# Multi-head attention between two expert layers: queries placed by transfers within SBUF, values multiplied in runs of three steps

### What does this kernel compute?

```python
q_C = (c_Q @ W_UQ.T)            # 128 per head
q_R = rope(c_Q @ W_QR.T, pos)   # 64 per head
q = concatenate([q_C, q_R]); k = concatenate([k_C, k_R])
scores = clip(einsum('bhqd,bhkd->bhqk', q, k), -80, 80)
weights = softmax(where(causal, scores, -inf) / sqrt(192))
out = einsum('bhqk,bhkd->bhqd', weights, v) @ W_O.T
```

### Which lines change?

The array of queries holds high and low parts in one tensor. The latent rows of both heads are split into high and low parts together, from PSUM, and so are the rotary rows, after one sum of 128 partitions. Eight transfers within SBUF per pair, issued by SyncE, put the parts where the scores read them. The values of three steps are multiplied in every third slot. Units, products, splits and the sums of the probabilities move to other slots. Lines that only rename are cut.

```diff
-            [("q_hi", [P, 2, 2, S], F32R), ("q_lo", [P, 2, 2, S], F32R),
-
-             ("qu", [P, 4, HALF], F32), ("kt", [P, 2, HALF], F32), ("rc", [P, HALF], F32), ("rs", [P, HALF], F32)])
+            [("q", [P, 2, 2, 2, S], F32R),
+
+             ("latent", [P, 2, HALF], F32R), ("turned", [P, 2, HALF], F32R), ("kt", [P, 2, HALF], F32), ("rc", [P, HALF], F32), ("rs", [P, HALF], F32)])
...
-        pair_ps = [ps[3][:, 1, :], ps[3][:, 0, :], ps[3][:, 1, :],
-                   ps[3][:, 0, :], ps[3][:, 0, :], ps[3][:, 1, :]]
+        pair_ps = [ps[3][:, 0, :], ps[3][:, 0, :], ps[3][:, 1, :],
+                   ps[3][:, 1, :], ps[3][:, 1, :], ps[3][:, 0, :]]
...
+            def place(p, half, par):
+
+                w = slice(half * HALF, (half + 1) * HALF)
+                sp.wait_ge(turned_lo, 2 * p + half + 1)
+                for h in range(2):
+                    sp.dma_start(q[DL:P, :, par, h, w].bitcast(F32),
+                                 turned[(1 - h) * DL:(2 - h) * DL, :, :].bitcast(F32)
+                                 ).then_inc(placed[half], 16)
+                sp.wait_ge(latent_lo, 2 * p + half + 1)
+                for h in range(2):
+                    sp.dma_start(q[0:DL, :, par, h, w].bitcast(F32),
+                                 latent[h * DL:(h + 1) * DL, :, :].bitcast(F32)).then_inc(placed[half], 16)
+
+            def slot(p, par, s, more):
+                if more and s in (5, 10):
+                    place(p + 1, s // 10, 1 - par)
+
+            place(0, 0, 0)
+            place(0, 1, 0)
+            pairs(sp, slot)
...
-                pe.wait_ge(ql_done, 2)
+                pe.wait_ge(placed[0], 64)
...
                 def slot(p, par, s, more):
                     first = type(p) is int and p == 0
                     q = NS * p + s
-                    if more and s == 1:
-                        pe.wait_ge(qs_done, 2 * p + 2)
-                        unit(0, 1 - par, pair_ps[0])
                     if s + 2 < NS or more:
                         if s + 2 == NS:
-                            pe.wait_ge(ql_done, 4 * p + 6)
+                            pe.wait_ge(placed[0], 64 * p + 128)
                         if s + 2 == KB:
-                            pe.wait_ge(ql_done, 4 * p + 4)
+                            pe.wait_ge(placed[1], 64 * p + 64)
                         if first and s + 2 == 2 * KB:
                             pe.wait_ge(klo_ready, 2)
                         pe.wait_ge(exp_done, q + 1)
                         scores((s + 2) % NS, par if s + 2 < NS else 1 - par)
 
-                    if s % 2:
-                        if s > 1:
-                            values_when_ready(p, s - 2, first, more)
-                        elif not first:
-                            values_when_ready(p - 1, NS - 1, False, more)
-                        values_when_ready(p, s - 1, first, more)
+                    if s == 0 and not first:
+                        for t in range(NS - 3, NS):
+                            values_when_ready(p - 1, t, False, more)
+                    if s % 3 == 0 and s > 0:
+                        for t in range(s - 3, s):
+                            values_when_ready(p, t, first, more)
                     if s == 3 and not first:
                         pe.wait_ge(add_done, added(p - 1, NS - 1))
                         pe.wait_ge(o_taken, 2 * p)
                         sums(1, sums_ps[1])
                     if more and s == 0:
                         pe.wait_ge(staged, p + 2)
-                        pe.wait_ge(qn_done, 4 * p + 4)
-                        if first:
-                            pe.wait_ge(qc_done, 2)
+                        pe.wait_ge(qs_done, 2 * p + 2)
                         unit(1, 1 - par, pair_ps[1])
-                    if more and s == 2:
-                        pe.wait_ge(qn_done, 4 * p + 6)
+                    if more and s == 1:
+                        pe.wait_ge(latent_lo, 2 * p + 2)
                         unit(2, 1 - par, pair_ps[2])
+                    if more and s == 3:
+                        pe.wait_ge(qc_done, 2 * p + 3)
+                        unit(0, 1 - par, pair_ps[0])
                     if more and s == 4:
-                        pe.wait_ge(qc_done, 2 * p + 3)
+                        pe.wait_ge(qs_done, 2 * p + 3)
                         unit(4, 1 - par, pair_ps[4])
-                    if more and s == 6:
-                        pe.wait_ge(qs_done, 2 * p + 3)
+                    if more and s == 7:
+                        pe.wait_ge(latent_lo, 2 * p + 3)
                         unit(5, 1 - par, pair_ps[5])
                     if more and s == 8:
                         pe.wait_ge(qc_done, 2 * p + 4)
                         unit(3, 1 - par, pair_ps[3])
-                    if s == 7:
+                    if s == 9:
                         pe.wait_ge(add_done, added(p, KB - 1))
                         pe.wait_ge(o_taken, 2 * p + 1)
                         sums(0, sums_ps[0])
 
                 pairs(pe, slot)
-                values_when_ready(NP - 1, NS - 1, False, False)
+                for t in range(NS - 3, NS):
+                    values_when_ready(NP - 1, t, False, False)
...
+                def latent_high(p, half, out):
+
+                    sc.wait_ge(unit_done, 6 * p + 3 * half + 3)
+                    if half == 1 or type(p) is not int or p > 0:
+                        sc.wait_ge(placed[1 - half], 64 * p + 64 * half)
+                    nc.scalar.copy(latent[:, 0, :], out).then_inc(latent_hi, 1)
+
+                def turned_high(p, half):
+                    sc.wait_ge(turned_done, 2 * p + half + 1)
+                    if half == 1 or type(p) is not int or p > 0:
+                        sc.wait_ge(placed[1 - half], 64 * p + 64 * half)
+                    nc.scalar.copy(turned[:, 0, :], rc[:]).then_inc(turned_hi, 1)
...
-                    if more and s == 1:
-                        nope(p + 1, 0, pair_ps[0])
-                    if more and s in (4, 10):
-                        j = 0 if s == 4 else 2
-                        high(4 * p + 4 + j, j, 1 - par)
-                        high(4 * p + 5 + j, j + 1, 1 - par)
-                    if more and s == 9:
-                        nope(p + 1, 1, pair_ps[3])
-                    if s == 5:
+                    if more and s in (3, 9):
+                        turned_high(p + 1, s // 9)
+                    if more and s in (4, 9):
+                        latent_high(p + 1, s // 9, pair_ps[0 if s == 4 else 3])
+                    if s == 7:
                         take(p, 0)
...
                 def rotary(p, half):
 
                     ve.wait_ge(qc_done, 2 * p + half + 1)
                     ve.wait_ge(qs_done, 2 * p + half + 1)
-                    for h in range(2):
-                        if type(p) is not int or p > 0:
-                            ve.wait_ge(ql_done, 4 * p + 2 * half + h - 3)
-                        w = slice((1 - h) * DL, (2 - h) * DL)
-                        nc.vector.tensor_tensor(qu[DL:P, 2 * half + h, :], rc[w, :], rs[w, :], ALU.add
-                                                ).then_inc(qr_done, 1)
-
-                def query_low(u, j, par):
-                    ve.wait_ge(qh_done, u + 1)
-                    h, c = j % 2, j // 2 * HALF
-                    nc.vector.tensor_tensor(q_lo[:, par, h, c:c + HALF], qu[:, j, :],
-                                            q_hi[:, par, h, c:c + HALF].bitcast(F32), ALU.subtract
-                                            ).then_inc(ql_done, 1)
+                    nc.vector.tensor_tensor(rc[:], rc[:], rs[:], ALU.add).then_inc(turned_done, 1)
+
+                def turned_low(p, half):
+                    ve.wait_ge(turned_hi, 2 * p + half + 1)
+                    nc.vector.tensor_tensor(turned[:, 1, :], rc[:], turned[:, 0, :].bitcast(F32), ALU.subtract
+                                            ).then_inc(turned_lo, 1)
+
+                def latent_low(p, half, out):
+                    ve.wait_ge(latent_hi, 2 * p + half + 1)
+                    nc.vector.tensor_tensor(latent[:, 1, :], out, latent[:, 0, :].bitcast(F32), ALU.subtract
+                                            ).then_inc(latent_lo, 1)
...
                 def slot(p, par, s, more):
                     first = type(p) is int and p == 0
+                    if first and s == 1:
+                        turned_low(0, 1)
                     clip(NS * p + s, s)
                     if first and s == 0:
                         with_cos(0, 1, first_pair_ps)
                         with_sin(0, 1, first_pair_ps)
                         rotary(0, 1)
-                    if first and s == 1:
-                        query_low(2, 2, 0)
-                        query_low(3, 3, 0)
+                        latent_low(0, 1, first_pair_ps[3])
                     if s == 4 and not first:
                         turn(2 * p - 1, sums_ps[1])
```

(74 more changed lines are left out.)

### What did one profiled run look like?

One profiled execution on the slowest core, in us unless ns is written; L12 is line 12 of the kernel. 1 busy time (PEld: TensorE's weight loads), 2 busy tenths in 40 slices (PEclk: granted clock), 3 DMA queues, 4 the chain that ended last, 5 costly groups with the idle time before them and its releaser, 6 DMA issues.

```text
span 517.9 us, 8881 instructions
## 1 busy us (share of the span) xinstructions
PE 494.8 (96%) x2832; PEld 379.2 (73%) x2832; DVE 453.8 (88%) x964; ACT 243.3 (47%) x388; POOL 87.8 (17%) x80
## 2 busy tenths in 40 slices
PE   5999999998889999999999999999999999999996
PEld 4888999997566665656665666655588988999995
DVE  6579899999789989999999999999756689899987
ACT  3363444444657464656465565554401263444441
POOL 1144335381021000000000000000000034335310
PEclk9799999999899999999999999999999899999999
DMA  8922111000000000000000000000220002111002
GB/s 281 420 67 62 56 41 41 0 2 1 0 1 1 2 0 2 1 0 0 0 0 0 0 0 0 0 0 3 82 61 22 1 10 61 54 41 41 0 1 82
DMA packets 9097, 18.56 MB, mean 36 GB/s; under 512 B 1136, under 2 KB 3184, under 8 KB 8944
## 3 DMA queue, kind: packets, MB, share of 16 engines
q1 hardware_dynamic: 8064, 17.17, 10.0%
q10 hardware_dynamic: 1008, 1.07, 0.7%
HBM read 17.19 MB, written 1.05 MB: 35 GB/s over the span
## 4 chain that ended last, share of the span: by engine, by line
PE 57%; DVE 28%; issue 9%; ACT 3%; DVEq 2%; DMA 1%; SPq 0%; ACTq 0%
PE ps L238 15%; PE ps L240 14%; PE ps L239 14%; PE ps L656 5%; DVE psum_acc L1139 5%; PE ps L545 4%; DVE qu L1098 3%; DVE q_lo L1104 3%; DVE x L982 3%; DVE pr L1118 2%; PE ps L526 2%; PE ps L553 2%; DVE pr L1114 2%; DVE psum_acc L1136 1%; DVE m_lo L988 1%
## 5 line engine op out<-in xcount | busy, mean ns | idle before, releaser
L786 ACT ACTIVATE pr<-ps 128x1024 f32<-128x1024 f32 (+1 forms) x96 | 77.2, 812 | 94.7 <-PE ps L240 94.5
L982 DVE SCALAR_TENSOR_TENSOR x<-ps,g_now,x 128x256 f32<-128x256 f32 x256 | 106.0, 476 | 14.7 <-PE ps L240 14.5
L323 POOL TENSOR_TENSOR w_hi<-w_raw,ones 128x512 fp32r<-128x512 f32 x28 | 29.7, 1060 | 345.6 <-DVE g L972 269.4
L238 PE MATMUL ps<-w_hi,m_hi 128*128 128x256 f32 x288 | 83.1, 289 | 4.8 <-DVE m_lo L988 4.6
L239 PE MATMUL ps<-w_lo,m_hi 128*128 128x256 f32 x288 | 82.0, 285 | 0.0
L240 PE MATMUL ps<-w_hi,m_lo 128*128 128x256 f32 x288 | 82.0, 285 | 0.0
L709 ACT ACTIVATE mm<-ps 128x512 f32<-128x512 f32 x72 | 43.1, 598 | 66.1 <-PE ps L240 62.4
L545 PE MATMUL ps<-pr,vv 128*64 128x512 f32 (+3 forms) x384 | 73.0, 500 | 1.0 <-DVE pr L1114 0.7
L988 DVE TENSOR_TENSOR m_lo<-mm,m_hi 128x512 fp32r<-128x512 f32 x72 | 66.8, 929 | 8.1 <-ACT m_hi L715 7.2
L238 PE MATMUL ps<-q_hi,kk_hi 128*128 128x512 f32 (+1 forms) x192 | 70.5, 367 | 1.3 <-DVE q_lo L1104 0.6
L715 ACT CAST m_hi<-mm 128x512 fp32r<-128x512 f32 x72 | 44.7, 621 | 54.2 <-PE ps L240 53.9
(11 more groups left out here) (120 smaller groups left out, 747.5 us busy)
## 6 DMA issues: line engine op xcount, KB each, us to landing
w_raw<-in_ffn SPq DMA_DIRECT2D x34, 256.0 KB, 2.7
wo<-in_wo SPq DMA_DIRECT2D x1, 2048.0 KB, 14.1
out<-x SPq DMA_DIRECT2D x8, 128.0 KB, 1.8
x<-in_x ACTq DMA_DIRECT2D x4, 128.0 KB, 3.7
x<-in_x SPq DMA_DIRECT2D x4, 128.0 KB, 3.2
w_raw<-in_ffn ACTq DMA_DIRECT2D x2, 256.0 KB, 6.9
uq<-in_uq SPq DMA_DIRECT2D x1, 512.0 KB, 7.9
uk<-in_uk SPq DMA_DIRECT2D x1, 512.0 KB, 8.4
```

The costliest lines, as they stand in the source:

```text
L238: nc.tensor.matmul(o, ah, bh, start=start, stop=False, skip_group_check=True)
L323: nc.gpsimd.tensor_tensor(w_hi[:, slot, :], w_raw[:, slot, :], ones[:, 0:1].to_broadcast([P, EW]), ALU.mult).then_inc(w_cut[f], 1)
L786: nc.scalar.activation(pr[:, s % NPB, :, 0:w], ps[s % 2][:, :, 0:w], ACT.Exp, scale=SCALE).then_inc(exp_done, 1)
L982: nc.vector.scalar_tensor_tensor(out=x[:, t, :], in0=unit_out(m, b), scalar=0.5 if j is None else g_now[:, t, j:j + 1], in1=x[:, t, :], op ...
```

### How fast was the old version?

| what | before |
|---|---|
| time, median (lowest to highest) | 518.35 us (517.42 to 520.01) |
| the profiled execution: its own time, its span | 519.7 us, 517.9 us |
| TensorE, VectorE, ScalarE busy in the whole span | 494.8, 453.8, 243.3 us |
| TensorE, VectorE, ScalarE busy in 225 to 250 us | 24.88, 24.55, 13.46 of 25.00 us |
| granted TensorE clock in 225 to 250 us | 1.00 |
| from the staging of weights in pair 0 (180.0 us) to that in pair 5 (317.8 us) | 137.8 us, 27.6 us a pair |
| wait view, 160 to 350 us: weight load of L238, waiting for ScalarE's L786 | 6.2 us, 7 times, longest 1.0 us |
| load of 256 KB by the sync queue, issue to landing | 2.7 us |

### What was predicted before the run?

TensorE and VectorE together were taken to bound the attention stage; about 8 us saved over seven pairs, against some 3 us lost at the first pair, was netted as about 5.5 us, giving 512.8 us, 8 in 10 between 507.5 and 518.5.

### What happened to the run time?

Run time went up by 2.7%.

The changed kernel takes 532.52 us (median of four, 529.5 to 535.08) where the kernel before took 518.40 us beside it: 1.0267 times as long, 95% interval 1.019 to 1.0344. The profiled execution took 535.04 us with a span of 532.8 us. The stage's middle is a little faster; its start loses far more.

The account below looks back on a forecast made before the run.

Parts of the forecast that it names:

- the first pair's placing of the queries: Start of the attention stage: four transfers follow the first low parts, so the first scores start some 3 us later.
- the gain in each later pair: Attention stage, each later pair: shorter waiting and fewer entries of values together save 1.3 us, over seven pairs 9 us.
- 8 us gained: Seven pairs of the attention stage: 9 us saved, counted as 8 us because VectorE's work falls just under TensorE's.
- The term of the transfers: Placing a half's queries within SBUF: transfers of some 5 us, estimated from 2.7 us for one 256 KB load.
- a wait for VectorE's low parts: Before the next pair's first scores: TensorE stands about 1 us for the queries' low parts; removing this saves 0.9 us a pair.
- two fewer runs of values: Attention stage: values enter and leave four times a pair instead of six, saving 0.4 us a pair.
- my figure: VectorE's work in each pair of the attention stage falls from 27.1 us to 25.5 us.
- What I left to TensorE: TensorE's remaining work in each pair of the attention stage, taken as 26.3 us.
- My path to a slower kernel: A half's transfers take 10 us or more, exponentials queue, 1 us more a pair: about 526 us; slower by over 0.5%: 0.13.

### Why was the prediction wrong?

I forecast 512.8 us, some 5.5 us less; the change made the kernel 14.1 us slower, 532.52 against 518.40 us. Two terms failed above all: the first pair's placing of the queries, taken as one delay of some 3 us, and the gain in each later pair, taken as 1.3 us. (Nor did the sum close: 8 us gained less 3 us is 5 us, not 5.5 us.)

**The main cause is the first pair.** There no earlier pair hides the placing of the queries. TensorE stood 5.8 us before the first scores and 7.3 us more before the second half's scores, each time for a transfer's landing. With the first pair's transfers replaced by copies on ScalarE and VectorE the changed kernel took 519.76 instead of 532.52 us, level with the 518.5 us before; with only the second half's replaced it took 525.22 us. With the whole first pair copied the kernel comes out level and not faster: at 27.02 us a pair some 3.9 us come back over seven pairs, by an estimate from 27.58 us before, and against them stand 2.1 us at the first pair and 1.1 us or more at the end of the stage.

**One wait was counted, and there were two.** I booked some 3 us for the first half and nothing for the second. The second half's units are issued behind the first half's scores, and its parts pass through the same two buffers, free once the first half has been placed; ScalarE splits its rotary rows only behind the third exponential, at 163.99 us. So its four transfers begin at 165.4 us, when the first half's scores have all been made, and land at 172.3 us. The two halves' delays stand one after the other.

**The term of the transfers was too small.** I took some 5 us for four transfers in a row, read from one load of 256 KB. The last rotary low part ended at 148.73 and the scores began at 155.81: 7.1 us, of which each issue on SyncE's queue takes 0.6 to 0.7 us and the last landing 4.9 us. The Trainium skill (DMA: Bandwidth & Descriptors, "Anatomy of one DMA — SWDGE (gpsimd) path") gives, for a transfer issued by GpSimd, about 2.0 us fixed and the bytes at 436 GB/s, by an estimate 2.6 us for 256 KB. A load from memory issued by SyncE took as much here, 2.6 us in the median. The transfers within SBUF, issued by SyncE in fours, took 3.6 and 3.9 us in the median; whether the row of four or the way within SBUF makes them longer, no run here separates.

**The clock was left out of the sum.** After each wait the score matmuls of 512 columns came every 0.43 us instead of 0.23 us: six at the first half and eleven gaps at the second, (6 + 11) x 0.2 = 3.4 us, and the six units 0.5 us more. The granted clock was 0.80 over 145 to 170 us, where it had been 1.00; with the copies in place of the transfers it was 1.00 again. 0.43 us is near 512 columns at 1.2 GHz, the lower of the two levels. The Trainium skill (TensorE: Matmul & The Clock Gate, "What's actually happening") names these two levels and says that the engine falls to the lower one when idle; the trace agrees for these two waits. The parts add up: 5.3 us later first scores (150.53 to 155.81), 7.3 us of second wait and 3.9 us of clock make 16.5 us, against 15.8 us lost up to the mark of pair 0.

**The gain in each later pair was misread.** I promised 1.3 us a pair: 0.9 us from a wait for VectorE's low parts and 0.4 us from two fewer runs of values. Measured are 0.52 us, 27.58 to 27.06. The 0.9 us was the idle time of the weight loads; TensorE was still multiplying values until 240.93 and then stood 0.13 us. The runs of values were sized about right where TensorE is the limit: with the transfers kept and the runs of three undone a pair took 27.37 us, 0.31 us more. The transfers alone brought 27.58 to 27.37, 0.21 us. The runs of three alone, on the old queries, made a pair longer, 27.79 us: VectorE was as full as TensorE there (24.34 and 24.26 of 25 us), and TensorE stood 0.69 us for its last low parts. Neither part gives the whole: the transfers alone already move the limit from VectorE to TensorE (23.23 and 25.00 of 25 us), and only then do fewer runs of values count. VectorE came out near my figure: 23.24 of 25 us is some 25.2 us over a pair of 27.06 us, by an estimate, against 25.5 us. What I left to TensorE was wrong: I took 26.3 us a pair, and it is busy 25.00 of 25.00 us at 27.06 us a pair.

**The end of the stage.** The prediction had no term for it. The last pair's sums, its copy of the output and its transposes come in later slots: TensorE stood 2.07 us before the output projection instead of 0.94 us, and in the profiled run of the changed kernel its first 16 matmul records then took 5.39 us instead of 3.72 us, at a granted clock of 0.72 over 385 to 391 us, 2.8 us in all. The wait is 2.07 us as well in the kernel before with the runs of three and these slots but no transfers, and in the changed kernel with the runs of three undone, so it goes with the slots.

The profiled run's balance is 15.8 us lost at the start, 3.7 us gained up to the last copy of an output (371.35 to 383.47, 12.1 us behind), and 2.8 us lost at the end: 14.9 us, the difference of the two spans. My path to a slower kernel, late transfers in every pair with the exponentials behind them, did not come: of the later pairs only the last shows TensorE waiting for a transfer, 0.66 us before its second half's scores. The slower kernel, to which I gave 0.13, came by the first pair.

### What carries over to other kernels?

A transfer that a pipeline hides costs its full latency wherever the pipeline fills: count, for the first round, the chain from the last producer to the first reader, once for each buffer that must come free again, and let the engines do that round if it is long. Idle time of weight loads is not idle time of TensorE; look for matmuls that run beside it before a wait enters a sum. A full engine's savings are worth only what the next full engine leaves, so two parts of a change are to be priced together.

### What was not expected of the hardware?

The waits of 5.8 and 7.3 us cost TensorE about 2 us more behind each, at the lower clock (0.43 us a matmul instead of 0.23 us); even 2.07 us of standing at the end of the stage was followed by 16 slow matmul records (5.39 us) in the changed kernel (5.41 us in the profiled runs of three experiments) and by fast ones (3.72 us) in the profiled run with the first pair's queries copied. Eight transfers of 256 KB in each later pair, 64 to 84 GB/s in the middle windows, left the matmuls there as fast as before, 0.23 us apart.
